# A new hand-written order of two interleaved lanes on all five engines of a transformer kernel

## The chip, the cores and the metric

The kernel runs on one core of a Trainium2 chip. A core has five engines with a queue each: TensorE (PE in the profile; its weight loads are PEld), VectorE (DVE), ScalarE (ACT), GpSimd (POOL) and SyncE (SP, which here only starts DMA transfers). Each engine takes its instructions strictly in program order and waits at semaphores. The metric is the device time of one execution in microseconds (us), the median of several runs.

## The reference

Four blocks, each after a layer norm and with a residual, on 8 sequences of 512 tokens with 128 features, all in float32:

```python
x = x + _L0_attn_ref(_layernorm(x, axis=-1), ...)   # softmax over queries, only its diagonal is used
x = x + _L0_ffn_ref(_layernorm(x, axis=-1), ...)    # two layers of 8-head local attention + GELU MLP
x = x + _L1_attn_ref(_layernorm(x, axis=-1), ...)   # 16-head causal attention, head size 8
x = x + _L1_ffn_ref(_layernorm(x, axis=-1), ...)    # router, top 2 of 8 SiLU experts of width 256, a shared one
```

In the kernel all 8 experts and the shared one are computed for every token, and the gate weights select.

## The kernel before

The work on a sequence is cut into two halves. The front half is `_L0_attn_ref` and `_L0_ffn_ref` (steps `ln`, `xn`, `tp`, `qkv`, `scores`, then for layer l: `qk`, `v`, `tn`/`tk` (turning q and k), `sm` (scores of the local attention), `ex` (their exponentials on ACT), `pt`, `pv`, `wo`, `mean`, `var`, `w1`, `w2`). The back half is `_L1_attn_ref` and `_L1_ffn_ref` (the entry, whose steps are named `n.ln`, `n.tp`, `n.q` and so on where it runs ahead of its half; `max`, which finds row maxima; `s` and `pv`; `turn`, `otp`, `wo`, `route`; and the experts, `moe<e><c>g`/`u` for gate and up, and `dn<e>`).

Two lanes run at once, each with half of the memory (SBUF and four PSUM banks). Lane B does the front half of sequence 0 (`front0`) and then the back halves of sequences 0 to 6 (`backs`). Lane F does the front halves of sequences 1 to 7 (`fronts`) and then the back half of sequence 7 (`back7`). A back half needs the front half of its sequence, whichever lane made it; otherwise the lanes share nothing but the engines. In each engine's program every lane is a generator that stops ahead of each step. A string of F and B per engine says which lane emits its next step:

```python
    for lane in order:
        next(lanes[lane], None)
```

So the strings in `ORDER` are a merge of two fixed sequences: 1936 steps on TensorE, 1208 on ScalarE, 1392 on VectorE, 304 on GpSimd, 120 on SyncE. Within a lane nothing can change places. Semaphores are counted per lane and signal, so any merge computes the same. A step that waits at the head of an engine's queue holds up everything behind it, of both lanes.

Lines that the text comes to: 507 and 512 are the helpers of all matmuls and of most transposes on PE; 1445 is GpSimd's power (inverse roots), 1468 its rotary sum, 1160 and 1161 are the rotary products on VectorE (`qk`, `rk`), 1184 keeps the turned k (`tk`), 1106 normalises (`xn`, `xn2`), 1100 ends the statistics (`ln`, `ln2`), 1198 finds maxima of the local scores (`sm`), 1210 keeps turned probabilities (`pt`), 1316 finds row maxima (`max`), 1418 multiplies a SiLU with its up product. On ScalarE 943 is `ex`, 988 the GELU (`w1`), 1051 the SiLU (`moe..g`), 1025 the exponentials of the back half (`s`), 977 and 979 the logarithm and exponential of `var`. ScalarE needs a table for each of Exp, Ln, Gelu and Silu; where two of them follow one another, the compiler puts an ACT_TABLE_LOAD between. Copy, Square and Identity need none of their own.

Of the kernel before, what the change touches and what calls it, by code (L numbers as in the profile page):

```python
# [52 lines left out]

ORDER = {
    "tensor": (
        "FBFBBFBFFFFBBBFFFBFFFBBFFFBFBFFFBFFBBFBFBFBFBFFBFBBBFFFFFBFFFFBBFFFFFFFBFBFBFBBFBFFBBBBFFFBFFBFFFFBBBBBBFBFB"
# [4 lines left out]
        "BBBBFBFBBFBBFFBBFBBBBBFBBBBBBFBBBFBBBBFBBBBFBFBFFFFBBBFFBBFBBBBBFBBBBFFFFBFBFBBBFBBFBBBBBFBBFFBBFFFFBBBBBBBF"
        "BFFFFBBFBBBFFBBBFFBFBFFFBFFFBFBFBBBBBBBFFBFBBBFFFFFBBBBFFBBFBBBBFBBBBBBBBFBFFFFBBFBBBBFBBBBFFBBBFBFBFBBBFBBB"
        "FBBBFBBBBBBBBBFBFBFFBBBFBFFBFBBBBBBBFBBBBBBBFBBBBBFBBBBBBBBBBBBBFBBBBFBFBFFFFBFBFBBFBFBBBBBBBFFBFFFBBFBFBBBB"
        "FBBBBBFBFFBFFFFBBBBBBBBFBBFBFBBFBFBFFBBBBFBFFBFBFFFBFFFBFFBBFBBFBBFBBBFFFFFBBBBFFBBBBFBBBFBBBBBBBBFFBBFBBFBB"
        "FFBBBBFBBBBFBBFBFBBBBBFBBBFBBBFBBBBBBBFBFBBFFBBBFBFBBBBBBFBBBBBFBBBFBBBBFBBBBBBBBBBFBBBFBBFBBBFBFBFFFFFBBBBF"
# [19 lines left out]
        "BBBBBBBBBBBFBFBBBBBFBBBBBBFBFBBBBBBBBBBFBBBBBBFFFBFBFFBBFFBFBBFFBBBBBFFBFBBFBBFBBFFFFFFFFFFFFFFFFFFFFFFBBBBB"
        "BBBBBFBBBFBBBFBBBBBBBBBBBBBBBBBBBBBBBBBBBBBBBBBBBBBBBBBBBBFFFFFFFFFFBFFFFFFFFFFFFFFFFFFFFFFBFFFFFFFFFFFFBFBF"
        "FFFBFFFFFFFFFFFFFFFF"
    ),
    "vector": (
        "BFFBBFBFFFFBFFFBBFBBBFBFFFFFFFBBFFFFFBBBFBBFBBFBFBFFBFBFFFBFBFFBFBFBFFFBBBFFFBFBBFFBBFBFFFBFFFFFFBFBFFFBFBBB"  # L90
        "FBFFBFFBBFBFFFBBFBBFBBBBBFFBBBFBFFFBBFBFFBFBBBBBFFBFFBFFFFBFBFBFFFFBFBFFFBFFBFBBFFBFBFBFBBBFFFFFFFFFFFBBBBBB"
# [2 lines left out]
        "BFFBBBFFFFBFFFFFFFFFFFFFFFFFFFBBBBFFBBFBBBBBBFBFBBBBBFBBBFBFFBFFFBBFBFBBFFFFBFFFBFBBBBFFFBFFFBBBFFBBFFFBFBFB"
        "FFFFFBBFFFBFFBBBBBFFBBFFBBBBFBBBBFBBFBBBBBBBFBBBBFBFBBBFBBBBFBBBFFBFBFFBBBBFFFFFBFFFFFFFFFFFFFFFBBBBFFBBFBBB"
        "FBFBBBBBBFBBFBBFFBBFBFFBFBBFFFFFBFBFBFFBBBBBFBFFBBBFFBFBFFFBFFBBFFFFBFFBFFBFFFBFBBFFBBFFBBFBBBBBBFBBFBBBBBBB"
        "BFBBBBFBBBBBFBBFBBBBFBBBFBBBBFFFFFBFFFFFFFFFFFFFFFFFBBBBFFFBFBFBBBBBBBFBBFBBFBBFBFFBBFBFFFBBBBFBFFFFFFBFBFBB"
        "BBFBFFFFBFBBBFFBFFFBFBFBFFBFFBFFBFFFFBBFFFBFBBBFBBBBBBBBBFBBFBBBBBBBFBBBBBBFFBFBBBBFBBBFFBFBFBBBBBFFFBFFFFFF"
# [1603 lines left out]
```

## Time and profile before

| | |
|---|---|
| median of 3 runs | 1766.73 us (1764.6 to 1767.65) |
| the profiled execution | 1764.6 us, of which the span of the trace 1762.2 us |
| instructions in the trace | 29615 |
| PE busy | 1541.2 us, 87% |
| PE weight loads | 909.4 us, 52% |
| DVE busy | 1233.2 us, 70% |
| ACT busy | 942.4 us, 53% |
| POOL busy | 598.1 us, 34% |
| mean granted TensorE clock | 0.97 of full |

The profiled execution is the fastest of the three runs. Busy shares are means over the whole span; where two lanes are merged, an engine that is idle for a moment is waiting for a step of the lane that is at the head of its queue, and the trace says for which.

### The profile page before, as it was taken

The page shows a single profiled execution, that of the slowest core. Times are in us where ns is not written, and L with a number is a line of the kernel's source. Part 1 is how long each engine was busy: PE and PEld are TensorE (multiplying, and loading weights), DVE is VectorE, ACT ScalarE, POOL GpSimd, SP SyncE. Part 2 cuts the span into 40 slices and gives each one's busy share as a digit, 9 for nine tenths or more (in the row PEclk, how much of TensorE's full clock was granted, in tenths as well). Part 3 has the DMA queues.
Part 4 walks back from the last instruction along what each step waited for, and adds up shares of the span by engine and source line. Part 5 has one row for each costly group of instructions (what it writes and reads, how often), then busy time and mean ns, then how long its engine had stood idle before and what let it go on. Part 6 is the DMA issues. An engine that isn't in the chain of part 4 may idle for free.

```text
span 1762.2 us, 29615 instructions
## 1 busy us (share of the span) xinstructions
PE 1541.2 (87%) x11563; PEld 909.4 (52%) x11632; DVE 1233.2 (70%) x2636; ACT 942.4 (53%) x1766; POOL 598.1 (34%) x401
## 2 busy tenths in 40 slices
...
GB/s 127 69 1 22 28 1 21 74 29 3 44 117 21 23 17 36 134 2 24 33 69 85 24 2 43 109 36 24 25 37 105 24 1 75 106 21 91 48 2 65
DMA packets 37290, 80.11 MB, mean 45 GB/s; under 512 B 6782, under 2 KB 22654, under 8 KB 33776
## 3 DMA queue, kind: packets, MB, share of 16 engines
...
q14 instruction: 46, 0.38, 0.1%
...
## 4 chain that ended last, share of the span: by engine, by line
PE 52%; DVE 24%; ACT 17%; issue 4%; POOL 3%; DMA 0%; SPq 0%; POOLq 0%; DVEq 0%; ACTq 0%
PE ps L507 47%; PE ps L512 5%; ACT bigs L1025 4%; ACT work L943 4%; DVE bsmall L1316 4%; DVE fsmall L1198 2%; DVE work L1161 2%; DVE work L1160 2%; DVE fsmall L1190 1%; DVE fsmall L1168 1%; POOL fsmall L1445 1%; ACT L977 1%; ACT L979 1%; POOL work L1468 1%; DVE fsmall L1202 1%
## 5 line engine op out<-in xcount | busy, mean ns | idle before, releaser
L1445 POOL TENSOR_TENSOR fsmall<-fsmall,consts 128x8 f32<-128x8 f32 (+1 forms) x140 | 202.5, 1457 | 265.5 <-DVE fsmall L1100 254.8
L507 PE MATMUL ps<-bxt,mw 128*128 128x512 f32 x504 | 250.2, 606 | 11.4 <-ACT bigs L1051 8.4
L507 PE MATMUL ps<-maskb,identb 128*128 128x128 bf16 (+1 forms) x1119 | 222.7, 236 | 29.6 <-ACT work L943 16.9
L1468 POOL TENSOR_TENSOR work<-work 128x1024 f32<-128x1024 f32 x56 | 134.1, 2395 | 283.7 <-DVE work L1161 283.6
L943 ACT ACTIVATE work<-ps,fsmall 128x128 f32<-128x128 f32 x448 | 164.5, 512 | 48.9 <-DVE fsmall L1202 48.8
L1316 DVE TENSOR_REDUCE bsmall<-ps 128x1 f32<-128x512 f32 (+3 forms) x308 | 177.0, 631 | 10.4 <-PE ps L507 10.0
L507 PE MATMUL ps<-wqkv,h 128*128 128x512 f32 x336 | 161.7, 610 | 13.6 <-ACT vs L903 6.8
L1499 POOL TENSOR_TENSOR work<-work,fsmall 128x1024 f32<-128x1024 f32 x56 | 106.3, 1898 | 185.3 <-DVE fsmall L1193 185.3
L1025 ACT ACTIVATE bigs<-ps 128x512 f32<-128x512 f32 x280 | 148.4, 661 | 19.0 <-PE ps L507 18.3
L512 PE MATMUL ps<-ident,work 128*128 128x128 f32 x924 | 135.9, 288 | 22.2 <-ACT work L943 13.3
L507 PEld LDWEIGHTS ps<-maskb,identb 128*128 128x128 bf16 x1152 | 111.3, 99 | 59.9 <-issue 57.1
L507 PEld LDWEIGHTS ps<-bxt,mw 128*128 128x128 f32 x504 | 86.6, 191 | 103.6 <-issue 61.2
L1051 ACT ACTIVATE bigs<-ps 128x512 f32<-128x512 f32 x126 | 75.3, 598 | 119.2 <-PE ps L507 118.7
L512 PEld LDWEIGHTS ps<-ident,work 128*128 128x128 f32 x924 | 107.7, 147 | 59.6 <-issue 19.5
L1418 DVE TENSOR_TENSOR bigs<-ps,bigs 128x512 f32<-128x512 f32 x126 | 86.3, 686 | 72.8 <-PE ps L507 36.7
L507 PEld LDWEIGHTS ps<-mw,bigs 128*128 128x128 f32 x1008 | 121.9, 193 | 25.8 <-issue 25.5
L507 PE MATMUL ps<-mw,bigs 128*128 128x128 f32 x1008 | 125.1, 278 | 4.3 <-DVE x L1406 4.3
L507 PE MATMUL ps<-work,w 128*114 128x512 f32 (+1 forms) x252 | 122.1, 609 | 5.0 <-ACT work L982 3.0
L507 PE MATMUL ps<-pks,pqs 96*128 96x128 bf16 (+3 forms) x448 | 106.8, 307 | 18.0 <-DVE bsmall L1316 13.2
L1445 POOL TENSOR_TENSOR bsmall<-bsmall,consts 128x4 f32<-128x4 f32 (+1 forms) x48 | 45.5, 952 | 197.7 <-DVE bsmall L1100 196.4
L507 PE MATMUL ps<-pqs,pks 128*128 128x256 bf16 (+3 forms) x416 | 96.7, 296 | 11.6 <-ACT bigs L1025 10.4
L507 PEld LDWEIGHTS ps<-wqkv,h 128*128 128x128 f32 x336 | 60.6, 192 | 87.6 <-issue 59.0
...
## 6 DMA issues: line engine op xcount, KB each, us to landing
...
```

The costliest lines, as they stand in the source:

```text
L507: return nc.tensor.matmul(o, a, b, start=start, stop=stop, skip_group_check=True)
L512: i = nc.tensor.transpose(bank[:, tt * P:(tt + 1) * P], src(tt), ident[:, :])
L943: i = nc.scalar.activation(R.pr[:, m, a, p, :], R.fb[2 * (m % 2) + a][:, p * P:(p + 1) * P], ACT.Exp, bias=R.pbias[:, m, k:k + 1], scale=R ...
L1025: nc.scalar.activation(R.big[n], R.bb[k % 3][:, :], ACT.Exp).then_inc(R.c_e.sem, 1)
L1051: nc.scalar.activation(R.silu[k % 3], R.bb[n % banks][:, :], ACT.Silu).then_inc(R.m_silu.sem, 1)
L1160: tt_(p4, q4[:, :, ::-1, :], t4.unsqueeze(1).broadcast_to([P, HEADS, 2, 32]), ALU.mult)
L1161: tt_(R.qk[:, m, j * INNER:(j + 1) * INNER].rearrange("p (a c) -> p a c", c=DH), R.fb[2 * (m % 2) + j].rearrange("p (a c) -> p a c", c=DH) ...
L1316: nc.vector.tensor_reduce(R.cmax[:, r, heads[0]:heads[-1] + 1, t], R.bb[k % 4][:, 0:cols * len(heads)].rearrange("p (a b) -> p a b", b=col ...
L1418: tt_(R.hid[e % 2][c], R.bb[n % banks][:, :], R.silu[(2 * e + c) % 3], ALU.mult).then_inc(R.m_hid.sem, 1)
L1445: return nc.gpsimd.tensor_tensor(out, x, consts[:, k:k + 1].broadcast_to([x.shape[0], x.shape[1]]), op)
L1468: nc.gpsimd.tensor_tensor(R.qk[:, m, :], R.qk[:, m, :], R.part[m % 2], ALU.add).then_inc(R.l_add.sem, 1)
L1499: nc.gpsimd.tensor_tensor(p3, p3, R.prec[:, m, :].unsqueeze(2).broadcast_to([P, HEADS, P]), ALU.mult).then_inc(R.l_pn.sem, 1)
```

## The change

Only the strings in `ORDER` change. No instruction is added, removed or altered, and each lane keeps its own sequence; the merge changes. The diff, cut (108 letters to a line; TensorE's string has 18 lines, ScalarE's 12, VectorE's 13):

```diff
 ORDER = {
     "tensor": (
-        "FBFBBFBFFFFBBBFFFBFFFBBFFFBFBFFFBFFBBFBFBFBFBFFBFBBBFFFFFBFFFFBBFFFFFFFBFBFBFBBFBFFBBBBFFFBFFBFFFFBBBBBBFBFB"
...
-        "BBFBBBBFBBBBBFBFFFFFBFBBBFFBBBFBBFBBBBBFBFBFFBBFBFBBFBFBBBBBFBFFBFFFFBBBBBBBBFBFBBBBFBBBBFBFFBFFBFBBFFBBBFBB"
...
-        "FFFFBFFFFFFFFFFFFFFBFFFFFBFFBFFFFFFFFFFFFFFFBFBFBBBFFBFFFFFFFFFFFFFFFFFFFFFFFFFFFFFFFFFBFFFFFFFFFFFF"
+        "FFBFBFFFFBBBBBFFFFFFFFFBFFBBBFFBFFFBBFFFBFBFBBFBBBBBFBFFFFBFFFBFBFFFFFFBFBBFFBFBFBFBFBBFFFBBFFFFFFBBBBBBFBFB"
...
+        "BBFBBBBBBBBFBFBFFFFBFBBBFBFBFBBFBFBBBBBFBFBFBBBFFFBBFBFBBBBBBFBFFBFFFFBBBBBBBFBFBBFBBFFBBBFBFBFBBBFFFBFFBBFB"
...
+        "FFFFFFFBFFFFFFFFFFFFFFFFFFFFFFFFFFFFFFFFFFFFFFBBBBFBFFFFBFFFFFFFFFFFFFFFFFFFFFFFFBFFFFFFFFFFFFFFFFFF"
     ),
     "scalar": (
-        "FBFBFFFFBBBBFFFFFFFFFBFFBBBBFFBFBFBBBBFFBBFFFFFBFFFFFBFBFFFBFBFBBBFFFFFFBBBBFBFFBFBFFBFFBBFFFBBFFFBFBBBBFBFF"
...
-        "BBBBFBFBFBBBBFFFBBBBBBFBBBBBFFFBBBBBBBBBBBFBFFFBFFFFFBBBFBFBFBBFFFBBBBBBFFBFFFFBBBFBBFFFFFFFFBFFFBBFFFFFBFFF"
...
-        "BBBBBBBBBBBFBFBBBBBFBBBBBBFBFBBBBBBBBBBFBBBBBBFFFBFBFFBBFFBFBBFFBBBBBFFBFBBFBBFBBFFFFFFFFFFFFFFFFFFFFFFBBBBB"
-        "BBBBBFBBBFBBBFBBBBBBBBBBBBBBBBBBBBBBBBBBBBBBBBBBBBBBBBBBBBFFFFFFFFFFBFFFFFFFFFFFFFFFFFFFFFFBFFFFFFFFFFFFBFBF"
...
+        "FBFBFFFFBFBBFBFFFFFFFFFFFFBBBBFBBBFBBBBFBFFBFFFFBFFFFFBBBFBBFFFFBBBBFFBFBFFFBBBBFFFFFFBFFBBFBFFFFFBBFBBBFBFF"
...
+        "BBBBFBFBBBBBBFFFBBFBBBBBBBBBFFFFBBBBFBBBFBBBBBFFFBFFFBBBBBFFBFBFBFBBFBBBFBFBBFFFFBBFFFFFBFFFFFFBFBFFBFBFFFFF"
...
+        "BBBBBBBBBBBFBFBBFBBBBBBBBBFBBBBBBBBBBBFBFBBBBFBFFFBBBFFBFFBBFFBFBBFBFBBBBFFBBFBFFBFFBFFFFFFFFFFFFFFFFFFBBBBB"
+        "BBBBBBBBFBBBBBBBBFFBBBBBBBBBBBBBBBBBBBBBBBBBBBBBBBBBBBBBBBBFFFFFFFFFFBBFFFFFFFFFFFFFFFFFFFFFFFFFFFFFFFFFFFBF"
...
     ),
     "vector": (
-        "BFFBBFBFFFFBFFFBBFBBBFBFFFFFFFBBFFFFFBBBFBBFBBFBFBFFBFBFFFBFBFFBFBFBFFFBBBFFFBFBBFFBBFBFFFBFFFFFFBFBFFFBFBBB"
...
-        "FBBBBBBBBBFBFFBBBFFBBBBBFFBBBBBBBBFBFBBBBBBFFBFFFFFFBBBBBBBFBBBBBBFBBFBFBFBBBFBBBFFFBBBFFBBFBFBBBBBBFFBBBBBB"
...
+        "BFFBFFFFFBFFFBFBBBFBFFBBFFFBFFFFFFBBFBFFBBFBFBBBBFFBFFFFBFFFBBBBBFBFBBFFBBFBBFFFBBFFFFBFBFFFFFFFBBFFFFBFBFBB"
...
+        "BFFBBBBFBBBBBFBBBFBFBFFBBBBBBBBBFBBBFBBBBFBBBBFFFFBBBBFFBBBFBBBBBBFBBBFBBFBFBFBBBFFFFBFBBBBFBFFBBBBBBFBFBFBB"
...
     ),
     "gpsimd": (
-        "FBFBFFFFFBFFFBFBBFFFBBFFFBBBFFBBBBBBBFBFFFFFFFFFFFFFFBFBFBBBBBBBBBBBBFBBBFFFFFFFFFBFFFFFFFFFFFFFFFFFFFFFFFFF"
+        "BFFFFBFFFFFFBBFFBBFBBFFFFBBBFBFBBBBBBBFFFFFFFFFFFFFFFFBBFBBBBBBBBBBFBBBBBFFFFFFFFBFFFFFFFFFFFFFFFFFFFFFFFFFF"
     ),
     "sync": (
-        "FBBFFBFFBBBFFBBBBBBFBBBBBFBBFBBBBFBBBBBBBFBBFBBBBFBBBBBBFBBFBBBBFBBBBBBFBBFBBBBBBBBBFBBFBBBBBBBBBBBFBBBFBFBB"
-        "FFBFFFFBBFFF"
+        "BFBFFFBFBBFBBFBBBBBBBBFBBBFBBFBBBBFBBBBBBFFBBBBBFBBBBBBFBFBBBBBFBBBBBBBFBFBBBBBBBBBFBBBBBBBFBBBBBBBFBBFBBBBF"
+        "FFFFFFBFFBBF"
     ),
 }
```

Counted over the whole strings: 1219 of TensorE's 1936 steps lie in stretches whose order differs, in 200 separate stretches; 581 of ScalarE's 1208 in 121; 784 of VectorE's 1392 in 162; 26 of GpSimd's 304 in 10, all of them among its first 83 steps; 53 of SyncE's 120 in 20. Between the stretches both strings have emitted the same number of steps of each lane. Written out with the steps' names, these are the places that the text below speaks of (numbers count an engine's steps from 1):

```
GpSimd 3-8
before  F.ln2 B.ln2 F.qk0.0 F.ik0.0 F.qk1.0 F.ik1.0
after   F.ln2 F.qk0.0 F.ik0.0 B.ln2 F.qk1.0 F.ik1.0
VectorE 19-41
before  B.x1 B.diag B.ln2 F.qk0.0 B.xn2 F.rk0.0 F.ss0.0 F.qk1.0 F.rk1.0 F.ss1.0 F.qk2.0 F.rk2.0 B.qk0.0 B.rk0.0 F.ss2.0 F.qk3.0 F.rk3.0 F.ss3.0 F.tk0.0 B.ss0.0 B.qk1.0 B.rk1.0 F.tk1.0
after   F.qk0.0 B.x1 F.rk0.0 F.ss0.0 B.diag B.ln2 F.qk1.0 F.rk1.0 F.ss1.0 B.xn2 F.qk2.0 F.rk2.0 F.ss2.0 F.qk3.0 F.rk3.0 F.ss3.0 B.qk0.0 B.rk0.0 F.tk0.0 B.ss0.0 F.tk1.0 F.tk2.0 B.qk1.0
TensorE 58-72
before  B.sm1.0 F.wo0.0 F.wo1.0 F.mean.0 F.var.0 B.sm2.0 B.sm3.0 F.w10.0 F.w1a0.0 F.w11.0 F.w1a1.0 F.w12.0 F.w1a2.0 F.w2.0 B.pt0.0
after   F.pv3.0 B.sm2.0 F.wo0.0 F.wo1.0 F.mean.0 B.sm3.0 F.var.0 B.pt0.0 F.w10.0 F.w1a0.0 F.w11.0 F.w1a1.0 F.w12.0 F.w1a2.0 B.pt1.0
ScalarE 65-77
before  B.ex10.0 B.ex11.0 F.mean.0 F.var.0 F.hn.0 F.w10.0 F.w11.0 F.w12.0 B.ex20.0 B.ex21.0 B.ex30.0 B.ex31.0 F.qk0.1
after   B.ex10.0 B.ex11.0 B.ex20.0 B.ex21.0 F.mean.0 F.var.0 B.ex30.0 F.hn.0 B.ex31.0 F.w10.0 F.w11.0 F.w12.0 B.pt0.0
TensorE 179-192
before  F.tn0.0 B.w2.1 F.tk0.0 F.tn1.0 B.out F.tk1.0 B.n.tp F.tn2.0 B.n.q F.tk2.0 B.n.k F.tn3.0 F.tk3.0 B.n.v
after   B.w2.1 B.out F.tn0.0 F.tk0.0 F.tn1.0 F.tk1.0 B.n.tp B.n.q F.tn2.0 B.n.k B.n.v F.tk2.0 F.tn3.0 F.tk3.0
ScalarE 597-610
before  F.mean.1 B.moe01g F.var.1 B.moe10g F.hn.1 B.moe11g B.moe20g F.w10.1 F.w11.1 F.w12.1 B.moe21g B.n.tp B.moe30g B.moe31g
after   B.moe01g B.moe10g F.mean.1 F.var.1 B.moe11g F.hn.1 B.moe20g F.w10.1 B.moe21g F.w11.1 B.n.tp B.moe30g F.w12.1 B.moe31g
VectorE 1091-1097
before  F.sm1.0 B.max21.0 F.rp0.0 F.sm2.0 B.max0.1 B.max1.1 B.max2.1
after   B.max18.0 B.max19.0 B.max20.0 F.rp1.0 B.max21.0 B.max0.1 B.max1.1
VectorE 1122-1126
before  B.max20.1 B.max21.1 F.pt2.0 F.pt3.0 B.maxturn.1
after   F.pt3.0 B.max19.1 B.max20.1 B.max21.1 B.maxturn.1
ScalarE 1172-1174
before  B.moe70g F.oc0.1 F.s10.1
after   F.s07.1 F.s08.1 F.s09.1
TensorE 1889-1894
before  F.route B.dn7 F.moe00g F.moe00u F.moe01g F.moe01u
after   F.route F.moe00g F.moe00u F.moe01g B.dn7 F.moe01u
```

## Rows read from the trace of the kernel before

**Rows 1.** The page: busy times (us, share, instructions), then the chain by engine.
```profile
PE 1541.2 (87%) x11563; PEld 909.4 (52%) x11632; DVE 1233.2 (70%) x2636; ACT 942.4 (53%) x1766; POOL 598.1 (34%) x401
...
PE 52%; DVE 24%; ACT 17%; issue 4%; POOL 3%; DMA 0%; SPq 0%; POOLq 0%; DVEq 0%; ACTq 0%
```

**Rows 2.** Windows: stretch and its length, busy us of each engine, granted clock, DMA.
```profile
0.00:60.00 60.00, 38.46 (x108) 18.80 (x109) 44.00 (x128) 24.21 (x46) 24.27 (x27) 0.91 0.36 113
...
270.00:303.00 33.00, 19.67 (x74) 11.10 (x73) 30.10 (x42) 9.20 (x16) 28.41 (x20) 0.79 0.12 28
1340.00:1391.00 51.00, 40.67 (x484) 28.40 (x488) 43.60 (x79) 22.20 (x51) 17.45 (x11) 0.90 0.26 57
1642.00:1705.00 63.00, 57.35 (x420) 32.00 (x423) 23.37 (x64) 37.20 (x61) 1.21 (x2) 1.00 0.07 22
```

**Rows 3.** Timeline of DVE, 33 to 63 us: start, length, what, idle before it.
```profile
36.60 0.28 DVE L1100 BATCH_NORM_AGGREGATE bsmall<-bsmall 128x2 f32<-128x6 f32 x3
...
40.42 1.11 DVE L1106 TENSOR_SCALAR x<-bxt,bsmall 128x128 f32<-128x128 f32 x4
...
51.53 0.68 DVE L1160 TENSOR_TENSOR pks<-ps,sinT 128x512 f32<-128x512 f32 x1
...
59.01 0.68 DVE L1184 COPY kts<-ps 128x512 f32<-128x512 f32 x1
```

**Rows 4.** Timeline of POOL, 28 to 72 us.
```profile
36.96 1.28 POOL L1445 TENSOR_TENSOR bsmall<-bsmall,consts 128x4 f32<-128x4 f32 x2 [5.33 <-DVE bsmall L1100]
...
45.11 1.65 POOL L1445 TENSOR_TENSOR fsmall<-fsmall,consts 128x8 f32<-128x8 f32 x1
```

**Rows 5.** Timeline of PE, 103 to 132 us.
```profile
111.46 1.12 PE L507 MATMUL ps<-h,mean_w 128*128 128x512 f32 x2 [1.49 <-DVE h L1225]
114.03 1.64 PE L507 MATMUL ps<-work,mean_w 128*128 128x512 f32 x2 [1.44 <-ACT work L974]
```

**Rows 6.** Timeline of ACT, 103 to 134 us.
```profile
107.80 2.90 ACT L943 ACTIVATE pqs<-ps,bsmall 128x128 f32<-128x128 f32 x8 [0.23 <-DVE bsmall L1202]
...
125.25 1.28 ACT L943 ACT_TABLE_LOAD   x1
```

**Rows 7.** Timeline of PE, 276 to 301 us.
```profile
292.90 1.11 PE L512 MATMUL ps<-ident,bxn 128*128 128x128 f32 x4 [10.08 <-DVE bxn L1106]
```

**Rows 8.** Timeline of DVE, 279 to 303 us.
```profile
286.60 6.25 DVE L1106 TENSOR_SCALAR bxn<-x,bsmall 128x128 f32<-128x128 f32 x4 [0.23 <-POOL bsmall L1445]
```

**Rows 9.** Groups of ACT by line (count, busy us, mean ns): table loads, first and last.
```profile
L1051 ACT ACT_TABLE_LOAD x28 | 35.9, 1283 | 0.5
...
L868 ACT ACT_TABLE_LOAD x1 | 1.3, 1283 | 0.7 <-PEq L1696 0.7
```

**Rows 10.** Timeline of ACT, 846 to 880 us.
```profile
861.11 1.28 ACT L988 ACT_TABLE_LOAD   x1
...
866.35 1.28 ACT L1051 ACT_TABLE_LOAD   x1
867.64 0.60 ACT L1051 ACTIVATE bigs<-ps 128x512 f32<-128x512 f32 x1
```

**Rows 11.** Timeline of DVE, 1339 to 1392 us.
```profile
1358.79 1.22 DVE L1198 TENSOR_REDUCE fsmall<-ps 128x8 f32<-128x1024 f32 x1 [1.30 <-PE ps L507]
...
1387.05 0.69 DVE L1210 COPY work<-ps 128x512 f32<-128x512 f32 x1 [1.85 <-PE ps L512]
```

**Rows 12.** Timeline of ACT, 1655 to 1712 us.
```profile
1679.26 1.28 ACT L1051 ACT_TABLE_LOAD   x1
...
1682.32 1.28 ACT L1025 ACT_TABLE_LOAD   x1
```

**Rows 13.** Timeline of PE, 1688 to 1762 us.
```profile
1704.63 3.33 PE L507 MATMUL ps<-mw,bigs 128*128 128x128 f32 x16
1707.75 7.42 PE L507 MATMUL ps<-h,wqkv 128*128 128x512 f32 x16
```

**Rows 14.** Timeline of DVE, 1688 to 1762 us.
```profile
1710.12 0.69 DVE L1418 TENSOR_TENSOR vs<-ps,kts 128x512 f32<-128x512 f32 x1 [1.06 <-PE ps L507]
```

More of the change, by code:

```diff
@@ L61 @@
[L61 to L65, printed above, removed]
@@ new lines @@
+        "BBBFBBBBFBBBBBBBBBFBBFBBFBBFBBBFBFBBBBFBBBFBBFBBBBBFBBBFBBBFBBBBBBFBBBBBFFBBFBFFBBBBBBBFBFBBFBFBBBFBBBBBBBFB"
+        "BBBBBBFBBBBBBBBFBFBFFFFFBFBBBFFBBBBBFBBBFBBBBBBFFFBFBBFFBFBBBFBBBBBFBFFBFFFFBBBBBFFFBFBFBFBBFBBBBFBFFBFBBFFF"
+        "FFFBBBFBFBBBBFBFFFFFBBFFBBBBFBFBBBBFBBFBBBBBBBBFBFFBBFFFBBBBFBBBBFFBFBBFBBFBBBBBBBFBBBBFFBBBBBBFBBBBBBBBFFBB"
+        "BBBBBFBBFBBFBBBFBBBBBBBBFBBBFBBBFBBBBBBBBFBFBFFFFBFBFBBFBBBFBBFBBBBFBBBBBFFBFFFFBBFBFBBBBBBFBFFBFFFFBBBBBBBF"
+        "BFFBFBFBBFBBFBBBFFBBFFFBFFFFFBBFFBBBBBBFFFFBFBBBBFFFBBBBFBBBFBBBFBBBFBBBBBBBFFFFFFBBBBFBBBBFBBFBFFBBFFBBBBBF"
@@ new lines @@
+        "BBBFBBBFFBBBBBBBFBFBBFBFFBBBFBBBBBBFBBBBBBBBFBBBFBBBBFBBBFBBBBFBBBBBBBBFBFBFFFBBFBBBBBFFBBBBBBBFBFBBFFBBFBBF"
+        "BBFBBFBBBFBFFBFFFFBBBBBBBBFFFBFFBFFBBFBBFBBFBBFFFBFFFFBFBFBBBFBBBFFFFFFFBBBBFFBBBFBBBBFBBBBBBBBBFBBFFFBFBFBB"
+        "BBFBBBBFBBFBBBFBBBBBBBBBFBBBFBFBBBBBBBFBBBBBBBFBBBBBBFFFBBFBBFBFBBBFBBBBBBBFBBFBBBBBFBBBBBBBBFBFBFFFBFBFFBBF"
+        "FBBBFBBFBBBBBBBFFBFBFFBFBBFBFBBBBBBFBFFBFFFFBBBBBBBBFFBFBFFBFBBFBBFFBBFFBFFBFFFBFBFBFBFBBBBBBFFFFFBBFFBBBBFF"
+        "BBBFBBBFBBBBBBBBBFFBFBFFFBBBBFBBBBFFBBBBFFBBFBBBBBBBBBFBBFBBBBBBBFFBBBFFBBBBFFBBBBBBBBFBBBFBBBFBBBBBBBBBBBFB"
@@ new lines @@
+        "BBFBBBBBBBBFBFBFFFFBFBBBFBFBFBBFBFBBBBBFBFBFBBBFFFBBFBFBBBBBBFBFFBFFFFBBBBBBBFBFBBFBBFFBBBFBFBFBBBFFFBFFBBFB"
+        "BBFBBBFBBBFBBBBBFBBBBBFBBBBBFBBFBFBBBBBBBBBBFBBBFBBFBFFBBBBBBBBBBBFBBBBBBBFBBBBBFBBFBBBBBBBBFBBBBBBFBBBBBFBB"
+        "FBBBBBBBFBBBBBBBBBFBFBBFBBFBBBBBBBBFBBFBBBBBFBBFBBBBFBBBBBFBFBBBFBBFBFBBBFFBBBFBBFBBBFBFBBFBBBBFFBFBFBBFBBBF"
+        "FBBBBFBBBBFBBBBFBBFBBBBBBBBFBBBFBBBFBBFFFBBBBFBBBBBBFBBBBBBBBBBBFBBBFBBBFBBFBBBBBBBBBBBBBBBBBBBBBBBBBBBBBBBB"
+        "FBBBBFFFBBFFFFFBFFBFFBBFFBBBBBFBFBBBBBFBFFFBFFFFBBFFBFBFFFFBFBBFBFFBBBFFBFFBFFBFBBFBBFBFFFFFFBFFFBFFBFFFFFFF"
@@ L85 @@
[L85 to L87 removed]
+        "FBFBFFFFBFBBFBFFFFFFFFFFFFBBBBFBBBFBBBBFBFFBFFFFBFFFFFBBBFBBFFFFBBBBFFBFBFFFBBBBFFFFFFBFFBBFBFFFFFBBFBBBFBFF"
+        "FFFBFBBBFBFFBBBFFBFFBFFFBBBBBFFBFBBFFFBBBBFBFBBBFBFFBFBBBBBFBFBFFFFBFFFBFBFFFBFFFBBFFFFFFFFFFFFFFFFFFFFFFFFF"
@@ L94 @@
[L94 to L98, printed above, removed]
```

42 lines of the change are left out of this document (19 added, 23 removed).

## Prediction, made before the changed kernel ran

> **What bounds the kernel now.** The page comes first. PE is busy 1541.2 us of a span of 1762.2 us, DVE 1233.2, ACT 942.4, and the chain that ended last runs 52% through PE, 24% through DVE and 17% through ACT [rows 1]. So PE is the engine with the least slack, but 221 us of the span (1762.2 less 1541.2) it waits, and nearly half of the chain lies elsewhere. The work of every engine is the same after the change. What a new merge can move is these 221 us, and nothing below 1541 us.
>
> The windows come second; they say where PE waits [rows 2]. In the first 60 us it is busy 38.5 us, while both lanes start empty. From 270 to 303 us it is busy 19.7 of 33 us, at a granted clock of 0.79, and DVE 30.1: a hole that one step makes. From 1340 to 1391 us PE is busy 40.7 of 51 us and DVE 43.6: there DVE sets the pace. In the last front stretch of the experts, 1642 to 1705 us, PE is busy 57.4 of 63 us with a full clock and little is left to gain. The timelines come third, each read beside the two merges written out with names: for a step that moves, when were its inputs ready, and what now stands behind it?
>
> **The change part by part.** In the opening lane F is put ahead of lane B. GpSimd's inverse root of `B.ln2` ran at 36.96 us, as soon as DVE's statistics (36.60 and 0.28 us) were done [rows 3, 4]. In the new order it stands behind `F.ik0.0`, which ended at 45.11 + 1.65 = 46.8 us: lane B gets it 9.8 us later unless lane F has by then been hastened. DVE's `B.xn2` stood at 40.42 us and the first product of lane B at 51.53 us, 11.1 us after it [rows 3]; from 48 us, where three steps of lane F now end, the same distance leads to about 59 us. Behind that product stands `F.tk0.0` in both orders, which DVE began at 59.01 us [rows 3]. With the pair `B.qk0.0`, `B.rk0.0` (four operations at a pitch of 0.6, 2.4 us) starting at 59 instead of at 56.6 us at the latest, lane F loses 2.4 us; if the steps of lane B close up behind their late start, nothing. I take +2 us, between 0 and +9.8 (all of lane B's lateness).
>
> Near 110 us lane B gets back ahead. `F.mean` and `F.var` on PE wait 1.49 and 1.44 us for DVE and ACT [rows 5]; the new order gives PE `B.sm2.0` ahead of them. On ACT, `B.ex20.0` stood behind the GELUs of lane F and needed a table load of 1.28 us at 125.25, though the two exponential steps before it had begun at 107.80 us [rows 6]; it now follows them, with no load. Against that, `F.mean`'s square now waits behind up to 2.9 us of exponentials [rows 6]. The waits filled and the load saved are 4.2 us. I take -2 us, between -4.2 and +2.9.
>
> The hole at 282.8 to 292.9 us is `B.n.tp` at the head of PE's queue: 10.08 us for DVE's normalisation, which took 6.25 us for four operations that take 1.11 us elsewhere [rows 3, 7, 8]. The cause stays: in the new order PE meets `B.n.tp` behind the same `F.tk1.0`, and the DVE and GpSimd work in front of it is the same set. `B.n.q` moves ahead of `F.tn2.0`, whose 1.1 us covered the copy that `B.n.q` waits for, so a wait of at most 1.1 us is added. I take 0, between 0 and +1.1.
>
> ScalarE changes tables more often. I counted, in both merges, each Exp, Ln, Gelu or Silu that follows another of them. For the order of before this gives the trace's own 109 loads (nine groups, from 28 down to 1) at 1283 ns each [rows 9]; for the new order 114. Five more are 6.4 us of ACT. The densest place is near 860 us: between the GELUs of `w1` and the SiLUs there are loads at 861.11 and 866.35 us [rows 10], and the new merge alternates the two kinds, which makes six loads of these two. ACT is idle 47% of the span, which would hide them; but an expert's gate waits for its SiLU, since only two banks are free there. With ACT 17% of the chain [rows 1] the cost is 1.1 us, with every load on the chain 6.4 us. I take +2 us, as the added loads sit where a short chain waits for ACT; bounds 0 and +6.4.
> The Trainium skill (ScalarE: Activation LUTs, section "What ACT_TABLE_LOAD costs") puts a switch at 1283 ns of load and about 1380 ns of drain, 2.66 us in all. The trace agrees on the load and shows no drain here: the load starts at 866.35 us and the SiLU at 867.64 us, 1.29 us later [rows 10]. By the skill's figure the five loads would be an estimated 13.3 us of ACT, and this term at most that.
>
> From 1340 to 1391 us DVE sets the pace, with 7.4 us idle. The new order lets each `sm`, `rp` and `pt` of lane F go ahead of several `max` of lane B, so lane F's exponentials start earlier and the row maxima fill DVE meanwhile. The idle times that this can close are the 1.30 us ahead of `F.sm1.0` and the 1.85 us ahead of `F.pt3.0` [rows 11]. I take -1.5 us, between -3.2 and 0.
>
> At the end, ACT's `B.moe70g` stood between two groups of exponentials with a load on either side, 1.28 us each [rows 12]; it moves to a place where another SiLU stands, and the pair of loads goes (they are in the count of 114). Later `B.dn7` held PE for 3.1 us (1704.63 to 1707.75) ahead of the first expert of the last sequence [rows 13]; now it follows three of its steps. DVE's first product then waits only for the gates, not 1.06 us more for PE [rows 14]. I take -2 us (1.06 and a part of the pair's 2.6), between -3.7 and 0.
>
> The sum is +2 - 2 + 0 + 2 - 1.5 - 2 = -1.5 us. Added bounds give -11 and +20; all terms at one end together are unlikely, and I put its own range at -8 to +8. These six places hold only a part of 200 stretches in which PE's order differs; the rest I take at nothing on balance, because each puts as many steps behind a wait as it frees, as far as the merges show.
>
> The profiled execution took 1764.6 us, so the sum makes it 1763.1. It is the fastest of three, 2.1 us under the median of 1766.73; the median becomes 1765.2 us. A measurement of this kernel can tell about 0.2%, 3.5 us, from no change.
>
> **Rivals.**
> *The waits of PE shrink all along.* Besides the first 60 us (21.5 us idle) and the hole (10.1 us), PE waits 221 - 32 = 189 us, for steps at its head while the other lane may have one ready. If the new merge is nearer to the times at which inputs really come, a twentieth to a tenth of that goes: -9.5 to -19 us, 1757 to 1748 us. For it: the waits are many and short. Against it: the places above cancel.
> *The two stretches of softmax and the end gain at their full bounds* (-4.2 - 3.2 - 3.7 = -11.1, with the opening's +2 and the loads' +2: -7 us), 1760 us. For it: in each the step that moves forward had its inputs. Against: DVE and ACT must follow in step.
> *Lane B never makes up its late start* (the other side). Lane B carries sequence 0, and its back half cannot begin before that front half ends; if the 9.8 us of the opening are still missing when `B.n.tp` comes, where it stood at 292.90 us, all seven back halves are late, and the sum becomes -1.5 - 2 + 9.8 = +6.3, up to +10 without the regain near 110 us: 1773 to 1777 us. It decides at the `n.tp` row: under 295 us it is false.
> *The table loads lie on the chain.* All five at full price and the alternation of banks with them: +6.4 instead of +2, and lane F's `out`, which the new order puts after four more experts' steps near 870 us, holds up the next sequence: 1770 us; by the skill's price for a switch the estimate would be 1776 us.
>
> **How the numbers follow.** The forecast, no change that can be told, has a chance of 0.28, and is the single likeliest case; its own range is 1758 to 1773. The shrinking waits have 0.20, the softmax stretches and the end 0.18 (together 0.38 faster), the late lane B 0.17 and the table loads 0.17 (together 0.34 slower). The range of 8 in 10 must reach into cases of both signs: from 1748, a tenth of PE's waits, to 1782, lane B's lateness (+10) with the loads at 6.4 (1766.7 + 16 is 1783; a little less than both in full). Faster by over 0.2%: 0.38; within: 0.28; slower: 0.34.
>
> **What the profile after would show.** ACT_TABLE_LOAD 114 times in place of 109. PE's row of 1541 us busy unchanged within a few us; its span less busy time is the whole result. `B.n.tp` with its wait of some 10 us still there, its start near 293 us if the opening costs 2 us and is regained near 110 us, near 300 us if it is not. The first gate of the last sequence's experts starts 2 to 3 us sooner after `route` than before. The load at `B.ex20.0` gone and six near 860 us. Wrong I am if one stretch among the 200, which I did not cost, makes a hole of its own as `B.n.tp` does: one such is worth 10 us either way.

## The result: 1.6% slower, outside the predicted range

| | before | after |
|---|---|---|
| median | 1766.95 us (1764.6 to 1767.65, 4 runs) | 1791.02 us (1790.58 to 1793.14, 4 runs) |
| ratio, 95% interval | | 1.0157 [1.0135, 1.0181] |
| the profiled execution | 1764.6 us | 1798.88 us |

The prediction said 1765.2 us, between 1748 and 1782. The changed kernel ran 21 times in all, with a median of 1794.6 us. The ratio goes by all of them (1794.63 over 1766.95 us is 1.0157); the four in the table would alone give 1.0136, so the change costs 24 to 28 us. The profiled execution of after is 8 us above the median in the table and 4 us above that of all its runs, so the delays read from it below are that much too large in all.

The page of after, busy times and then the chain by engine [rows 1]:

```profile
PE 1562.0 (87%) x11632; PEld 919.2 (51%) x11632; DVE 1229.1 (68%) x2636; ACT 949.2 (53%) x1771; POOL 597.3 (33%) x401
...
PE 56%; DVE 20%; ACT 13%; DMA 5%; issue 3%; SPq 1%; POOL 1%; POOLq 0%; DVEq 0%; ACTq 0%
```

Two shares of the chain are new: transfers, 5% where it was 0%, and SyncE's queue, 1%. PE's busy time is 21 us more with the same instructions. A part of this is 69 products that the trace of before lacks (e4 below, the old order but for one step and with all 11632 recorded, has 1553.0 us); the rest goes with a lower clock, see the last section. For the same reason PE was idle for less than the 221 us that the prediction starts from: p1 below, with all 11632 recorded and a time like that of before, is idle for 213 us.

The windows [rows 2], the last two moved by 29 and 38 us, about the delay of this execution at their place:

```profile
0.00:60.00 60.00, 34.08 (x88) 16.79 (x88) 40.55 (x120) 19.19 (x39) 19.53 (x25) 0.91 0.30 93
270.00:303.00 33.00, 20.80 (x78) 11.22 (x76) 30.51 (x45) 10.60 (x18) 28.43 (x20) 0.84 0.12 28
1369.00:1420.00 51.00, 41.98 (x470) 27.20 (x470) 41.37 (x73) 22.94 (x52) 12.30 (x7) 0.88 0.25 56
1680.00:1743.00 63.00, 55.84 (x400) 30.70 (x399) 21.97 (x69) 35.61 (x60) 1.21 (x2) 0.97 0.07 20
```

None of these four stretches, on which the prediction rested, holds more than a part of the loss (the third has the wait of 5.4 us named below). The view that shows it is the list of PE's waits (engine and line, what it waited for, us in total, times, longest). After:

```profile
PE ps L512 <- DVE fxn L1106: 27.4, 9, 11.9
PE ps L507 <- DMA pqs<-scr_partsb: 24.9, 6, 6.8
PE ps L507 <- DVE bsmall L1316: 18.0, 22, 2.5
...
PE ps L507 <- DMA v2s<-vs: 4.7, 1, 4.7
```

Before:

```profile
PE ps L512 <- DVE fxn L1106: 27.1, 8, 11.5
PE ps L507 <- DVE bsmall L1316: 16.2, 23, 2.1
PE ps L507 <- DMA pqs<-scr_partsb: 0.7, 1, 0.7
```

Added up over the whole list, the waits for ACT fall from 101.5 to 91.7 us and those for DVE from 98.3 to 95.5. The waits for transfers go from 0.7 to 29.6 us. `pqs` are the packed parts of q and k that `B.max0.0`, the first step of a back half's attention, reads. `B.n.save` writes them to DRAM with one transfer and reads them back with 24, all started by SyncE. The six waits are one for each back half of lane B from its second on: 6.8, 5.1, 0.7, 3.1, 5.4 and 3.9 us. The back half of lane F has one more, which the profile puts down to no transfer: its parts stand in another tile, `work`, and were read back by the same kind of step, begun 17.2 us before:

```profile
1627.94 0.27 PE L507 MATMUL ps<-work 96*128 96x128 bf16 x1 [3.77 <-issue]
```

**One entry, step by step.** PE around 525 us (start, length, what, in brackets the idle time before and its cause). After:

```profile
519.59 2.05 PE L507 MATMUL ps<-mw,bigs 128*128 128x128 f32 x16
528.40 0.29 PE L507 MATMUL ps<-pks,pqs 96*128 96x128 bf16 x1 [6.76 <-DMA pqs<-scr_partsb]
528.48 0.31 PE L507 MATMUL ps<-maskb,identb 128*128 128x128 bf16 x1
...
546.86 0.48 PE L507 MATMUL ps<-work,v2s 128*64 128x64 f32 x4 [4.71 <-DMA v2s<-vs]
```

Before:

```profile
519.68 2.02 PE L507 MATMUL ps<-mw,bigs 128*128 128x128 f32 x16 [1.28 <-DVE x L1406]
...
522.08 1.10 PE L507 MATMUL ps<-kts,qts 64*64 64x128 f32 x32
...
524.87 1.10 PE L507 MATMUL ps<-kts,qts 64*64 64x128 f32 x32
525.91 0.23 PE L507 MATMUL ps<-pks,pqs 96*128 96x128 bf16 x1
525.98 0.22 PE L507 MATMUL ps<-maskb,identb 128*128 128x128 bf16 x1
```

Before, `F.sm2.0` and `F.sm3.0` (522.08, 524.87) stood between `B.dn8` (519.68) and `B.max0.0` (525.91). The new merge puts `B.max0.0` straight behind `B.dn8`; PE waits 6.76 us at its head, with the two steps of lane F behind it. VectorE has the same exchange, and its row is idle 7.11 us there:

```profile
529.48 0.69 DVE L1316 TENSOR_REDUCE bsmall<-ps 128x4 f32<-128x512 f32 x1 [7.11 <-PE ps L507]
```

SyncE's queue in after, 498 to 526 us:

```profile
507.52 0.44 SPq L1585 DMA_DIRECT2D scr_partsb<-bigs  x1
513.79 1.13 SPq L1593 DMA_DIRECT2D pks<-scr_partsb  x3
514.96 3.00 SPq L1596 DMA_DIRECT2D pqs<-scr_partsb  x9
518.00 1.11 SPq L1593 DMA_DIRECT2D pks<-scr_partsb  x3
519.15 3.16 SPq L1596 DMA_DIRECT2D pqs<-scr_partsb  x9
...
522.76 0.47 SPq L1570 DMA_DIRECT2D v2s<-vs  x1
```

`B.n.save` (507.52) waits 5.8 us for its own write, then issues 24 reads in 8.5 us, and the parts are there 20.9 us after it began; before the distance was 20.7 us (505.18 to 525.91), with no wait. At the other five entries at which PE waits for `pqs` in after, it is 19.2 to 19.5 us. `F.v23.0`, which shifts v for lane F, was issued at 497.5 us, ahead of it; the new string puts it behind, at 522.76. The slower of its two transfers landed 23.5 us after its issue (the tile `v2s`, us from issue to landing, after and then before):

```profile
DMA to landing us min/median/max: 14.4/19.0/23.5
```

```profile
DMA to landing us min/median/max: 4.5/5.4/6.2
```

So the moved step came 25 us late and its transfer took 17 us longer, issued behind the reads and an expert's weights (22.3 us in e4 below, where it is moved alone, and 7.5 us in h5, where it is put back). That it queued behind them is not in the trace, only the time. The Trainium skill (DMA: Bandwidth & Descriptors, section "Queues, rings and completion order") says that each DMA engine consumes the descriptors of a ring in order, and the 23.5 us fit that.

**Where the delay stands.** A wait leaves the order of what follows unchanged, so delays can be read at points up to which both strings have emitted the same steps of each lane. TensorE's start there, less that of before, in us, each from one profiled execution:

```
before's time       120    313    509    533    542    729    735    907   1156   1346   1511   1598    end
after              -0.9   -1.6   +1.1  +13.6  +14.3  +11.0  +16.9  +22.7  +26.4  +29.5  +22.1  +29.7  +34.9
s1_new_to_522      -0.5   -0.1   +1.2   +1.3  +12.8  +12.8  +12.8  +12.8  +12.7  +13.7  +11.8  +12.1  +12.2
s2_new_522_935     -1.7   -0.5   +0.6   +3.9   +2.4   -0.9   +5.2  +11.0  +12.7  +12.7  +12.5  +12.7  +12.7
f2_max_ahead       -0.0   +0.2   +0.3   +6.1   +6.1   +7.9  +11.8  +13.9  +17.1  +18.5  +20.6  +22.3  +24.8
f3_max_back_swap.  -1.8   -3.6   +0.9   +6.8   +5.3   +2.0   +3.7  +13.0  +17.9  +21.3  +16.6  +18.5  +20.2
h3_max_back_on_two -1.4   -4.3   -2.1   -2.5   -3.2   -6.5   -4.7   +3.0   +6.1  +10.2   +5.8   +5.1   +7.0
x1_mended_to_692   -1.2   -3.1   -1.4   -1.8   -2.5   -3.6   -4.3   -3.8   -4.0   -2.8   -4.1   -3.2   -3.4
```

At 120, 533, 542, 729, 907, 1511 and 1598 us the step that comes next is another one in after than in before, so a wait ahead of that step is in the number too; read at one and the same step, after has +27.2 at 1523 us and +26.7 at 1597 us, not a dip to +22.1.

In after the first 509 us net to +1.1. Then come +12.5 at one entry, +5.9 at the next, +5.8 from there to 907 us, and more on the way to the end.

### The profile page after: what moved, and what is told of

Its sections match the earlier page's. It is cut to its first block, busy times and chain, and to the rows that moved or that the text cites. A ratio compares the mean times of both kernels' runs of the same rounds, so it can differ in the third digit from the quotient of the medians.

```text
span 1797.0 us, 29686 instructions
## 1 busy us (share of the span) xinstructions
PE 1562.0 (87%) x11632; PEld 919.2 (51%) x11632; DVE 1229.1 (68%) x2636; ACT 949.2 (53%) x1771; POOL 597.3 (33%) x401
## 4 chain that ended last, share of the span: by engine, by line
PE 56%; DVE 20%; ACT 13%; DMA 5%; issue 3%; SPq 1%; POOL 1%; POOLq 0%; DVEq 0%; ACTq 0%
PE ps L507 51%; PE ps L512 5%; ACT bigs L1025 4%; ACT work L943 3%; DVE bsmall L1316 3%; DMA pqs<-scr_partsb 2%; DMA scr_partsb<-bigs 2%; DVE fsmall L1198 1%; DMA v2s<-vs 1%; DVE fsmall L1190 1%; DVE work L1161 1%; DVE work L1160 1%; ACT L977 1%; SPq L1596 1%; DVE fxn L1106 1%
## 5 line engine op out<-in xcount | busy, mean ns | idle before, releaser
L507 PE MATMUL ps<-maskb,identb 128*128 128x128 bf16 (+1 forms) x1152 | 234.8, 246 | 15.5 <-ACT work L943 11.8
L1316 DVE TENSOR_REDUCE bsmall<-ps 128x1 f32<-128x512 f32 (+3 forms) x308 | 178.2, 632 | 38.5 <-PE ps L507 37.8
L507 PE MATMUL ps<-pks,pqs 96*128 96x128 bf16 (+3 forms) x448 | 109.5, 313 | 44.6 <-DMA pqs<-scr_partsb 24.9
L507 PE MATMUL ps<-pqs,pks 128*128 128x512 bf16 x448 | 107.9, 306 | 12.9 <-ACT bigs L1025 8.8
```

The source lines that it names most:

```text
L507: return nc.tensor.matmul(o, a, b, start=start, stop=stop, skip_group_check=True)
L1316: nc.vector.tensor_reduce(R.cmax[:, r, heads[0]:heads[-1] + 1, t], R.bb[k % 4][:, 0:cols * len(heads)].rearrange("p (a b) -> p a b", b=col ...
```

## Experiments

Ratios are to the kernel before, run on the same chip beside each, with their 95% intervals. All change strings in `ORDER` alone.

**SyncE's string by itself.** First theory: SyncE's queue, which the prediction had not costed at all, carries the loss.

```diff
 e1: the kernel before (the first 33 of the string's 120 letters)
-    "sync": ("FBBFFBFFBBBFFBBBBBBFBBBBBFBBFBBBB"
+    "sync": ("BFBFFFBFBBFBBFBBBBBBBBFBBBFBBFBBB"
 e2: the kernel after (the same)
-    "sync": ("BFBFFFBFBBFBBFBBBBBBBBFBBBFBBFBBB"
+    "sync": ("FBBFFBFFBBBFFBBBBBBFBBBBBFBBFBBBB"
 e3: the kernel after, SyncE's steps 20 to 23 (e4: the reverse, in the kernel before)
-B.dn6 B.n.save B.dn7 F.v23.0
+F.v23.0 B.dn6 B.n.save B.dn7
```

> The kernel before with only SyncE's string of the change. Theory (SyncE's queue carries most of the loss: v's shift for sequence 3 now stands behind the 25 packing transfers of B.n.save, and other steps of lane F stand behind later ones of lane B): 1767 + 15 to 24 = 1782 to 1791 us, with TensorE's F.wo0.0 near 556 us instead of 543. Rival (the merges of TensorE, VectorE and ScalarE cost it, and SyncE only shows where it goes): within 4 us of 1767.

> The changed kernel with SyncE's old string. Theory (SyncE's queue): 1791 - 15 to 24 = 1767 to 1776 us. Rival (the other engines' merges): 1787 to 1791 us, as late as the change itself.

> The changed kernel with one step of SyncE put back: F.v23.0 of the third front ahead of B.dn6, B.n.save and B.dn7. Theory (a late step stays late for all that comes after it): the 13.5 us that both lanes lost at 523 to 557 us are regained to the end, 1777 to 1779 us. Rival (later stretches have room and absorb it, so the 24 us have their cause behind 557 us): 1787 to 1791 us.

> The kernel before with this one step of SyncE moved as the change moves it, behind B.dn6, B.n.save and B.dn7. Theory: 1767 + 13 = 1780 us, with v's shift taking over 20 us from issue to landing. Rival (without the other merges the shift is late but hidden or made up): within 4 us of 1767.

Measured: e1 1.0041 [1.0027, 1.0055] (1775.94 us), e2 1.0212 [1.019, 1.0235] (1806.58 us), e3 1.0141 [1.0117, 1.0166] (1792.57 us), e4 1.0035 [1.0019, 1.0052] (1773.81 us).

The theory fell: all four miss what it expected. In the old merge the new string costs 7 to 8 us and the one swap 6 of them. In the new merge the old string makes it worse, not better, and undoing the swap gives nothing back that can be told (1.0141 against 1.0157): a queue's order is good or bad only beside those of the other queues. PE's waits for transfers, e4 and then e2:

```profile
PE ps L507 <- DMA v2s<-vs: 7.6, 1, 7.6
```

```profile
PE ps L507 <- DMA pqs<-scr_partsb: 23.9, 6, 5.9
PE ps L507 <- DMA v2s<-vs: 6.7, 1, 6.7
PE ps L507 <- DMA mw<-in_experts: 5.1, 1, 5.1
```

The wait for the packed parts is there with either string of SyncE (23.9, 24.9; in e3 23.7).

**The loss by stretch.** Old strings with the new ones in one stretch, on all five engines, cut where both have emitted the same steps.

```diff
 s1: TensorE's steps 1-436 (to 522 us), s2: 437-919, s3: 920-1395, s4: from 1396
-old letters of all five strings in the stretch
+new letters of all five strings in the stretch
```

> The new strings up to 522 us (TensorE's first 436 steps, SyncE's 23), the old ones from there. Theory (the time is lost where the step differences of the profiles grow, and a lost microsecond stays): the moved step of SyncE is in it, so +6 to +9, and nothing else of the opening: 1774 to 1777 us. Rival (what the opening gains or loses shows only in how the later merge fits it): anywhere, with later steps drifting by over 3 us against the trace of one swap made.

> The new strings from 522 to 935 us only (TensorE's steps 437 to 919), the old ones elsewhere. Theory (losses by stretch): in the trace of one swap undone this stretch grows from +1 to +15, so 1778 to 1782 us. Rival (the stretch costs only because the lanes come into it shifted): within 4 us of 1767.

> The new strings from 935 to 1340 us only (TensorE's steps 920 to 1395). Theory (losses by stretch): there the difference only goes from about +15 to +14 for lane B and +14 to +16 for lane F, so 1767 to 1770 us. Rival (each new stretch costs alike, the difference hides it because the old order loses there too when late): 1775 us or more.

> The new strings from 1340 us to the end (TensorE's steps from 1396). Theory (losses by stretch): the difference grows from +14 to +30, so about 1783 us. Rival (the prediction's gains of 1.5 us in the softmax stretch and 2 us at the end hold if lanes come in unshifted): 1762 to 1766 us.

Measured: s1 1.0067 [1.0049, 1.0084], s2 1.0068 [1.0043, 1.0094], s3 1.0048 [1.0028, 1.0068], s4 1.0018 [0.9997, 1.004]. Only s2 fits the theory; s1 is 1 us above it (1778.07 us) and has a wait of 10.7 us for `v2s` in its trace, so its cost is in the main that of the one moved step of SyncE. PE waits for the packed parts in the other three (7.0, 7.4 and 3.7 us in s2, s3 and s4). s3 cost 8.5 us where the trace of after had shown almost none, s4 3 us in place of 16. The four add up to 2.0%, more than the change's 1.6%. So what a stretch costs depends on what it joins, and the differences between two traces are no ledger of causes. But within each splice the delay stays as it is once the old order runs again: s1 has +12.8 at 542 us and +12.2 at the end.

**The first row maximum.** The step on PE that waited for the packed parts, put back (f1), put ahead in the old order (f2), and f1 with e3's swap undone (f3). Five of the places differ enough to be moved; at 528 us it reads:

```diff
 f1: the kernel after, TensorE at 528 us (likewise near 747, 1169, 1545 and, for F.max0.0, 1628 us)
-B.dn8 B.max0.0 B.max1.0 F.sm2.0 B.max2.0 F.sm3.0
+B.dn8 F.sm2.0 F.sm3.0 B.max0.0 B.max1.0 B.max2.0
 f2: the kernel before, the same steps (near 747 us B.dn8 goes ahead with B.max0.0)
-B.dn8 F.sm2.0 F.sm3.0 B.max0.0
+B.dn8 B.max0.0 F.sm2.0 F.sm3.0
```

> The changed kernel with one TensorE step per round put back where the old order has it: the first row maximum of a sequence (B.max0.0 in the rounds near 528, 747, 1169 and 1545 us, F.max0.0 near 1628) stands again behind the one to four steps of the other lane (or turns) that it had been put ahead of. Theory (TensorE waits at this step for the packed parts that SyncE's 25 transfers bring; 24.9 us of such waits in six places against 0.7 before): the moved steps fill the waits, -12 to -20 us of the change's 1791 to 1795: 1773 to 1781 us, and the wait for pqs<-scr_partsb on TensorE falls under 8 us. Rival (the transfers come late whatever stands ahead, so lane B only waits elsewhere; the loss has its cause in the other 190 stretches): 1787 us or more.

> The kernel before with only these TensorE steps moved as the change moves them, ahead of the one to four steps that filled the time until the packed parts came. Theory: 1767 + 10 to 18 = 1777 to 1785 us, with a wait of 3 to 6 us for pqs<-scr_partsb in each of five rounds. Rival (in the old order the parts are there in time): within 4 us of 1767.

> f1_max_back and the one step of SyncE put back as well (F.v23.0 of the third front ahead of B.n.save). Theory (both moves together are the loss; each lost microsecond stays): 6 to 9 us under f1_max_back, 1765 to 1773 us. Rival (the shift of v was hidden behind the wait for the packed parts or the reverse, so that only one of the two counts): as f1_max_back within 3 us.

> The old strings, with the new ones in one stretch alone, 838 to 904 us, where the new merge puts GELUs and SiLUs of ScalarE by turns (six table loads where there were two). Theory (each added load costs its 1.28 us where a gate waits for it): +3 to +6 us, 1770 to 1773 us. Rival (the loads lie in ScalarE's idle time): within 2 us of 1767.

Measured: f1 1.0102 [1.0081, 1.0123] (1784.97 us), f2 1.0095 [1.0073, 1.0118] (1784.38 us), f3 1.0099 [1.0078, 1.0119] (1784.03 us), u1 1.0023 [1.0005, 1.0042] (1770.02 us).

f2 is the clearest run: five moves among 1936 steps of TensorE, nothing else, cost 17 to 18 us. Its time fits the expectation, its waits do not: PE waits at four of the five places, not five, and for 3.5, 2.9, 3.1 and 2.0 us, 11.4 us together, no more than a part of the cost; the last section has the rest. f1 gives back 6 to 10 us, less than expected (its waits for the parts are still 9.3 us), and f3 nothing more. u1, in which ScalarE changes between GELU and SiLU six times where it did so twice, costs 3.7 us (0.9 to 7.4); the new letters of the other engines in this stretch are in it too.

Why f1 and f3 stop halfway is in VectorE's rows of f3 (the row maximum is L1316, `F.sm2.0` and `F.sm3.0` are L1198, between them `F.rp0.0` and `F.rp1.0`):

```profile
527.67 0.69 DVE L1316 TENSOR_REDUCE bsmall<-ps 128x4 f32<-128x512 f32 x1 [5.50 <-PE ps L507]
528.28 1.21 DVE L1190 TENSOR_REDUCE fsmall<-work 128x8 f32<-128x1024 f32 x1
529.64 0.64 DVE L1316 TENSOR_REDUCE bsmall<-ps 128x4 f32<-128x512 f32 x1
530.20 1.21 DVE L1198 TENSOR_REDUCE fsmall<-ps 128x8 f32<-128x1024 f32 x1
```

PE makes the product later now, but VectorE's string still has it first: VectorE waits 5.50 us, and the steps of lane F behind it with it.

**Both queues.**

```diff
 h3: f3, and VectorE at 530 us (likewise at the later entries, by one to four steps, at two of them by one the other way)
-B.dn8 B.max0.0 F.rp0.0 B.max1.0 F.sm2.0 F.rp1.0 F.sm3.0
+B.dn8 F.rp0.0 F.sm2.0 F.rp1.0 F.sm3.0 B.max0.0 B.max1.0
 h1: the kernel after with all engines' old letters from 512 to 560, 720 to 772, 1130 to 1185, 1337 to 1390, 1506 to 1560 and 1597 to 1640 us
 h5: h1, and SyncE's steps 20 to 23
-B.dn6 B.n.save B.dn7 F.v23.0
+F.v23.0 B.dn6 B.n.save B.dn7
```

> The changed kernel with the old strings of all engines in six stretches alone, those in which a back half begins: 512 to 560, 720 to 772, 1130 to 1185, 1337 to 1390, 1506 to 1560 and 1597 to 1640 us (394 of TensorE's 1936 steps). Theory (the loss sits where TensorE and VectorE meet the first row maxima too early; in the changed kernel's trace the delay grows there by 14 + 7 + 4 + 5 + 4 + 4 us and by nothing on balance elsewhere): 1765 to 1771 us. Rival (the loss is spread over all that moved, a fifth of it in these stretches): about 1786 us.

> f3_max_back_swap_undone with VectorE's first row maximum of each sequence put back as well behind the same steps of the other lane as in the old order (by one to four steps; two places move by one step the other way). Theory (f1 and f3 kept VectorE waiting for a product that TensorE now makes later, with F.rp0.0, F.sm2.0 and F.sm3.0 behind it): 6 to 10 us under f3's 1784, 1774 to 1778 us. Rival (VectorE has slack there): 1782 us or more.

> h1_six_entries_old with SyncE's F.v23.0 of the third front put back as well, ahead of B.n.save (the stretch of h1 on SyncE began behind it). Theory (h1 uncovered the late shift of v, for which TensorE waited 10.0 us in its trace; two waits had lain over one another in the changed kernel): 10 to 11 us under h1's 1789, 1777 to 1779 us. Rival (the shift is late for another reason, or lane B then waits instead): 1785 us or more.

Measured: h3 1.0049 [1.0036, 1.0062] (1774.98 us), h1 1.0117 [1.0102, 1.0132] (1788.82 us), h5 1.0074 [1.0054, 1.0095] (1779.9 us).

h3 falls 9 us under f3, inside its expectation. The same steps in the same rows now (h3):

```profile
521.39 1.23 DVE L1198 TENSOR_REDUCE fsmall<-ps 128x8 f32<-128x1024 f32 x1 [0.42 <-PE ps L507]
...
524.24 1.17 DVE L1198 TENSOR_REDUCE fsmall<-ps 128x8 f32<-128x1024 f32 x1
526.25 2.47 DVE L1316 TENSOR_REDUCE bsmall<-ps 128x4 f32<-128x512 f32 x4
```

With it two thirds of the change's loss are undone (1.57% to 0.49%) by moving a step one to four places at up to six entries, on two engines, and one step of SyncE. h1 missed its expectation by 18 us. Its trace shows why for a part: the stretch on SyncE began behind the moved step, and with the hole at `B.max0.0` gone the late v stands bare.

```profile
PE ps L507 <- DMA v2s<-vs: 10.0, 1, 10.0
```

h5 puts that step back too and is 8 to 9 us faster than h1. The same swap was worth nothing that can be told in e3 and f3, 6 us in e4 and 8 to 9 us here: in the changed kernel it lay under the other hole. The rest of h1's miss was not taken apart; its trace still waits 4.7 us at `B.max0.0` near 1365 us and 4.7 us at `F.max0.0` near 1627 us, where old entries meet lanes that come in differently.

**The predicted gains alone.**

```diff
 p1: the kernel before with all engines' new letters from 1340 to 1597 us
 p2: p1, and the new letters from 97 to 120 us and from 1690 us on
 x1: h3's letters to 692 us (TensorE's first 648 steps), the old ones from there
```

> The old strings with the new ones from 1340 to 1597 us only (332 of TensorE's steps). Theory (in s4_new_from_1340 the delay fell in this stretch from +1.5 to -4.9 us, before it rose at the last entry): -5 to -7 us, 1760 to 1762 us. Rival (the old merge behind it takes the gain back at the seam): 1765 us or more.

> p1_new_1340_1597 with two more new stretches: 97 to 120 us (the place near 110 us that the prediction put at -2; there the changed kernel's delay fell from +3.3 to -0.9) and from 1690 us to the end (predicted at -2 with the earlier pair of loads; it fell from +36.7 to +34.9). Theory: -4 and -2 us under p1, 1754 to 1758 us. Rival (near 110 us the change only made up its own late start, and the two lanes are bound elsewhere): p1 - 2, 1758 to 1760 us, or as p1.

> The strings of h3_max_back_on_two up to 692 us (TensorE's first 648 steps), the old ones from there. Theory (at that point the trace of h3 is 4.6 us ahead of the kernel before on TensorE, VectorE and ScalarE alike, and with the old strings behind it a difference stayed as it was in every splice so far): 1762 to 1764 us, faster than both kernels. Rival (the 4.6 us are the clock's or the one profiled run's, as the 4.9 us of s4 were, of which p1 kept nothing): 1766 to 1769 us.

Measured: p1 1.0004 [0.9994, 1.0014] (1768.61 us), p2 0.9987 [0.9975, 0.9999] (1767.18 us), x1 0.9985 [0.9971, 1.0] (1764.42 us). The stretch with the 7.4 us of idle VectorE gave nothing; the fall from +0.9 to -4.9 us that s4's trace had shown there (1346 to 1597 us) is not in p1's (+1.6 to +0.9), though both have the same strings up to there. The other two places, put at -4 together, gave 1 to 3 us in p2; x1 gained 1.8 to 2.6. Both are at the edge of what can be told from no change: the runs point to no version that is clearly faster than the kernel before.

## Why the prediction was wrong

The step that failed is the last term of its sum: "the rest I take at nothing on balance, because each puts as many steps behind a wait as it frees". It named its own danger ("if one stretch among the 200, which I did not cost, makes a hole of its own as `B.n.tp` does"), and five moved steps did, each the first row maximum of a back half (6.8, 5.1, 3.1, 3.9 us in lane B and 3.8 us in lane F). f2 shows the move on TensorE as a cause, 17 to 18 us in the old merge; f3 and h3 show it for TensorE and VectorE in the new one. The argument for zero compared how many steps move; what counts is whether a moved step's input is fixed by something that the merge doesn't move. Here this is a chain of 21 us through SyncE and the DMA engines, and the trace of before shows both ends of it: `B.n.save` begins at 505.18 and `B.max0.0` at 525.91, with no wait, because two steps of lane F fill the time between. Nor did SyncE's 53 moved steps have a term.

- *Opening, +2, and near 110 us, -2.* Borne out on balance, but not in the size of lane B's lateness: VectorE's first product of lane B began at 64.79 us, 13.3 us later than before, not near 59 us, and past the 9.8 us taken as all of its lateness. At 120 us the delay was -0.9 and at 313 us -1.6. p2 and the traces don't separate the two further.
- *The hole of `B.n.tp`, 0; the late lane B as a rival.* Right: it starts at 293.02 us, under the 295 that made the rival false.

```profile
293.02 1.12 PE L512 MATMUL ps<-ident,bxn 128*128 128x128 f32 x4 [8.88 <-DVE bxn L1106]
```

- *The rival in which PE's waits shrink.* Together they grew, from 211.0 to 226.3 us. Those for other engines shrank by 13 us, under 29 us more for transfers. Whether the new merge earns these 13 us or the transfers' waits only cover them is not shown; in h3, with 6.9 us left for transfers, the waits for ACT are back at 101.8 us and those for DVE at 90.5.
- *Table loads, +2.* The count of 114 is right (ACT x1771 against x1766 [rows 1]), the load at `B.ex20.0` is gone, and the GELUs and SiLUs alternate near 885 us. u1 puts this stretch, with four of the five added loads and the other engines' new letters, at +3.7 us, inside the bounds of 0 and 6.4. Its interval reaches down to 0.9.
- *1340 to 1391 us, -1.5.* Not borne out. The delay rose from +23.6 us (at 1334) to +26.6 us (at 1390) over the stretch. `B.n.save` began 28.9 us late there (1322.52 to 1351.45 us) while PE was 22 to 24 late, and `B.max0.0` waited 5.4 us for its parts, at an entry where the new merge had not put it ahead on TensorE. Neither f1 nor h3 removes this wait. p1, with no delay to begin with, neither lost nor gained there: 1.0004 [0.9994, 1.0014] is -1.1 to +2.5 us.
- *The end, -2.* Right in size within the trace: the delay falls from +36.5 at `F.route` to +34.9. `B.dn7` no longer stands ahead of the first gate:

```profile
1741.08 2.82 PE L507 MATMUL ps<-h,wqkv 128*128 128x512 f32 x6
1743.74 1.95 PE L507 MATMUL ps<-mw,bigs 128*128 128x128 f32 x16
```

Against this, the entry of the last back half lost 7.9 us (+26.7 at 1597 us of before's time to +34.6 at 1605): it is the wait of 3.77 us at the moved `F.max0.0`, with slower products behind it, and had no term.

What stays open: the last 0.5% of h3. Its trace is 4.7 us ahead at 735 us, 3.0 behind at 907 and 10.2 behind at 1346. u1's stretch lies in the first of these two steps; behind the second its trace still has the wait of 5.4 us at the entry after 1340 us (at 1350.38 us). No run takes the rest apart.
